# When the sync engine loads the next expert's weights: one wait for three matrices, or one for each

### Which function is being tuned?

```python
# x (128, 64, 256), adj (128, 64, 64); layernorm without gain
hidden = layernorm(x)
Wh = hidden @ W                                   # 256 x 256
e = leaky_relu(Wh @ a[:256] + (Wh @ a[256:]).swapaxes(1, 2), 0.2)
attention = softmax(where(adj > 0.5, e, -9e15), axis=1)
x = x + elu(attention @ Wh)

xt = layernorm(x).reshape(8192, 256)
top_vals, top_idx = top_k(xt @ Wg + bg, 2)        # of 8 experts
top_probs = softmax(top_vals)
for w1, w3, w2, g in experts:                     # 256x512, 256x512, 512x256
    h = silu(xt @ w1) * (xt @ w3)
    y = y + g[:, None] * (h @ w2)
x = x + y
```

### What does the change do?

Before, the sync engine waited once for the low part of matrix 2 of the expert before, and then issued three loads. Now each of the three loads has its own wait, for the low part of the same matrix. The first expert's loads wait for nothing, as before.

```diff
-            def load_weights(e):
+            def load_weights(e, first=False):
                 for m, v in enumerate((w1_v, w3_v, w2_v)):
+                    if not first:
+
+                        after(sp, wlo_ready, 3 * e - 2 + m)
                     sp.dma_start(wst[:, m, :].rearrange("p (k n) -> p k n", k=v.shape[2]),
                                  v[bass.ds(e, 1)].rearrange("e p k n -> (e p) k n")).then_inc(w_loaded, 16)
...
                 if k == -1:
-                    load_weights(0)
+                    load_weights(0, first=True)
                 if k % 2 == 0 and k > 0 and here.exists(NG):
-                    after(sp, wlo_ready, 3 * here.pair)
                     load_weights(here.pair)
```

### What did one profiled run look like?

One profiled execution on the slowest core, in us unless ns is written; L12 is line 12 of the kernel. 1 busy time (PEld: TensorE's weight loads), 2 busy tenths in 40 slices (PEclk: granted clock), 3 DMA queues, 4 the chain that ended last, 5 costly groups with the idle time before them and its releaser, 6 DMA issues.

```text
span 889.3 us, 23210 instructions
## 1 busy us (share of the span) xinstructions
PE 797.3 (90%) x6536; PEld 689.5 (78%) x6537; DVE 609.2 (68%) x1695; ACT 371.2 (42%) x744; POOL 490.3 (55%) x491
## 2 busy tenths in 40 slices
PE   7897789887765299999999999999999999999993
PEld 6676667675644188888998899889899988888982
DVE  5899988898978664666666566566575575566652
ACT  2675664664653042333433333233343343334330
POOL 4324887777876744545546355355455354455554
PEclk9999879799875599999999999999999999999997
DMA  6354485575453632323323223233233232233221
GB/s 168 108 169 149 133 255 179 140 244 181 118 192 118 225 121 84 103 84 113 105 80 93 86 87 99 66 91 105 78 107 93 61 117 80 78 97 113 77 66 60
DMA packets 76174, 105.02 MB, mean 118 GB/s; under 512 B 19534, under 2 KB 58574, under 8 KB 76114
## 3 DMA queue, kind: packets, MB, share of 16 engines
q1 hardware_dynamic: 56434, 52.63, 21.8%
q0 software_dynamic: 19104, 50.63, 16.8%
q10 hardware_dynamic: 576, 1.07, 0.3%
HBM read 60.58 MB, written 45.53 MB: 119 GB/s over the span
## 4 chain that ended last, share of the span: by engine, by line
PE 42%; DMA 19%; DVE 18%; issue 12%; POOL 3%; SPq 1%; POOLq 1%; ACT 1%; DVEq 1%; ACTq 0%
PE bank L1470 8%; PE bank L1471 8%; PE bank L1472 8%; DMA xs<-out_dram,yidx 8%; DMA wst<-in_L_ffn_W_dram 5%; PE bank L1497 4%; PE bank L1498 4%; PE bank L1499 4%; DMA out_dram<-xs,yidx 3%; DVE wmax L1036 3%; DVE wall L1052 3%; PE bank L1457 2%; POOL out_dram L651 2%; DVE uu L918 2%; DVE xs L1258 1%
## 5 line engine op out<-in xcount | busy, mean ns | idle before, releaser
L1470 PE MATMUL bank<-rows,wall 128*128 128x256 f16 (+1 forms) x1136 | 300.0, 268 | 0.8 <-DVE xs L1235 0.8
L1472 PE MATMUL bank<-rows,wall 128*128 128x256 f16 (+1 forms) x1136 | 299.8, 268 | 0.0
L1471 PE MATMUL bank<-rows,wall 128*128 128x256 f16 (+1 forms) x1136 | 299.8, 268 | 0.0
L651 POOL DMA_INDIRECT out_dram<-xs,yidx x128 | 129.7, 1013 | 160.2 <-DVE xs L1258 132.7
L790 ACT ACTIVATE exh<-xs 128x512 f16<-128x512 f32 (+1 forms) x142 | 86.4, 609 | 293.3 <-DVE xs L1235 293.3
L642 POOL DMA_INDIRECT xs<-out_dram,yidx x128 | 137.8, 1076 | 84.4 <-DMA out_dram<-xs,yidx 39.0
L589 POOL DMA_INDIRECT disp<-rows,idx x128 | 132.5, 1035 | 55.3 <-issue 41.5
L1258 DVE SCALAR_TENSOR_TENSOR xs<-bank,gate,xs 128x256 f32<-128x256 f32 (+1 forms) x142 | 65.3, 469 | 125.3 <-DMA xs<-out_dram,yidx 109.6
L1497 PE MATMUL bank<-wall,exh 128*128 x540 | 147.3, 273 | 0.6
L1498 PE MATMUL bank<-wall,exh 128*128 x540 | 147.3, 273 | 0.0
L1499 PE MATMUL bank<-wall,uu 128*128 x540 | 147.3, 273 | 0.0
(11 more groups left out here) (206 smaller groups left out, 1163.3 us busy)
## 6 DMA issues: line engine op xcount, KB each, us to landing
wst<-in_L_ffn_W_dram SPq DMA_DIRECT2D x24, 512.0 KB
x1s<-disp SPq DMA_DIRECT2D x36, 260.0 KB, 2.9
xs<-in_x_dram SPq DMA_DIRECT2D x16, 512.0 KB, 5.4
out_dram<-x1s SPq DMA_DIRECT2D x16, 512.0 KB, 6.1
whs<-disp SPq DMA_DIRECT2D x28, 260.0 KB
adjs<-in_adj_dram SPq DMA_DIRECT2D x16, 128.0 KB, 6.4
disp<-rows,idx POOLq DMA_INDIRECT x128, 4.0
xs<-out_dram,yidx POOLq DMA_INDIRECT x128, 2.8
```

Source lines behind the costliest of these rows:

```text
L651: v.indirect_dma_start(out_rows, bass.IndirectOffsetOnAxis(ap=tokens_of(t)[:, j:j + 1], axis=0), yr[t % 2][:, j, :], None, bounds_check=T - 1,
L1470: v.matmul(dst, hi, xh[:, k, :], start=(k == 0), stop=False)
L1471: v.matmul(dst, hi, xl[:, k, :], start=False, stop=False)
L1472: last = v.matmul(dst, lo, xh[:, k, :], start=False, stop=(k == KD - 1))
```

### How long did it take before?

| quantity | value |
|---|---|
| time, median of three | 890.2 us |
| profiled execution: its time, its span | 891.08 us, 889.3 us |
| TensorE busy | 797.3 us (90%) |
| VectorE busy | 609.2 us (68%) |
| GpSimd busy | 490.3 us (55%) |
| ScalarE busy | 371.2 us (42%) |
| VectorE busy between 126 and 159 us | 29.68 of 33 us |
| GpSimd busy between 126 and 159 us | 25.76 of 33 us |
| loads of a weight matrix | 24, of 512 KB each |

### Faster or slower?

The kernel now needs 1.2% less time.

The changed kernel takes 881.0 us (median of four, 880.12 to 884.13); the ratio to the kernel before is 0.9884, 95% interval 0.9856 to 0.9911. That is 9 to 10 us: the medians lie 9.2 us apart, and the ratio, which takes in a fourth execution of the kernel before, gives 10.3 us. The forecast was 882.7 us with a range of 879.5 to 888.

A forecast was written before the change was run, and what follows sets the result against it. VectorE was taken to set the first stage's pace; of its 9.5 us wait for weights, 7 to 8 us were to come through past GpSimd, the second stage unchanged: 890.2 - 7.5 = 882.7 us, range 879.5 to 888.

The forecast's parts named there:

- The third load lands early, so the wait disappears wholly: First stage, VectorE's reduction: third load lands near 145 us, three us before VectorE asks; minus 9.5 us at most.
- GpSimd's queue is nearly full, so 7 to 8 of the 9.5 us will come through: First stage, GpSimd's row stores: it can give up about 9 us, so 7 to 8 us of 9.5 pass through.
- The strongest other way: First stage: earlier weight transfers delay row stores and adjacency loads, GpSimd becomes pacemaker, VectorE's saving turns into waits; near 891 us.

The follow-up runs named there:

- second profile: The change as it is, unaltered, executed and profiled once more, against the kernel before: 881.05 us, ratio 0.9898 (0.9852 to 0.9943).

### Why was the prediction right, and where it was too careful?

**The main cause.** In the first stage VectorE sets the pace, and for six of the eight experts it stood idle until the next expert's weights had landed: 9.5 us in all before, none after. The kernel became 9 to 10 us faster (0.9884 of its time, interval 0.9856 to 0.9911). Between VectorE's reductions for the second and the eighth expert the kernel before took 198.9 us and the change, in its second profile, 189.0 us: without the wait of 9.5 us the two are alike within 0.4 us. The matrix stage that follows began 10.9 us earlier there (293.53 against 304.45 us). With the third matrix loaded later than before, VectorE's wait grew to 38.7 us and the kernel took 921.6 us: 29.2 us more wait, 31.4 us more time. The time follows this wait, up and down.

**"The third load lands early, so the wait disappears wholly": the wait did disappear.** The last of the three issues stays behind the third low part, but it is one matrix instead of three that VectorE then has to wait for. It was there when VectorE came to the reduction, 6.4 us after its issue in the pair looked at; how much earlier it landed, three us by the forecast, no trace shows. With only one matrix loaded early the wait was gone as well (882.5 us): two matrices land within 5.85 us of their issue, three needed 7.05. So it counts how much is left to load at the end, and when: with the third matrix alone, but issued late, VectorE waited more than ever. The Trainium skill, "DMA: Bandwidth & Descriptors", section "Rules for kernel authors", gives the general form: issue the DMA early, compute, and wait on its semaphore late. The trace agrees: the same bytes, the first of them issued 12.7 us ahead of the time at which VectorE was ready for them instead of 6.9, cost VectorE nothing. Taking the later loads away altogether (878.4 us) brought only 2.6 us more by the medians.

**"GpSimd's queue is nearly full, so 7 to 8 of the 9.5 us will come through": too careful.** This is the term of the sum that was mis-sized. The median fell by 9.2 us, in a second measurement by 10.4 us (891.4 to 881.05 us), where the forecast had 7.5 us. The intervals alone hardly part 7.5 from 9.5 us, but the stretch between VectorE's reductions for the second and the eighth expert, 9.9 us shorter in the second profile, does. That GpSimd is nearly full was true: its gaps between stores take 24.5 us of 167 after the change, 24.7 before. But the discount rested on no row. Its waits, 6.1 us for adjacency loads and 3.1 us for VectorE, were counted as about 9 us that it could give up, and that is nearly what it gave: in the second profile of the change 0.8 us of them is left, in the first, with its stretch at the lower clock, 6.5 us. The wait for adjacency loads fell along with the change itself: these loads stand behind the weights on the sync engine, and with the weights issued earlier their median from issue to landing went from 6.4 to 4.9 us (5.2 in the second profile). Whether the gain would have been smaller without this relief no run shows: in every run without VectorE's wait GpSimd's wait for adjacency loads was nearly gone too.

**The strongest other way, "the earlier transfers collide with the row stores and GpSimd becomes the pacemaker, near 891 us": did not happen.** GpSimd's wait for loads fell, as just told. The relief of GpSimd is not the cause of the gain either. With one adjacency load of each pair put ahead of the weights, GpSimd's wait for them was gone, and the kernel took 887.2 us; VectorE's wait for weights had fallen by 2.8 us in it, and that matches the 2.7 us by which the next stage began earlier. GpSimd then waited 9.2 us for VectorE in place of 3.1 us: it followed VectorE. With the third matrix late GpSimd's wait for adjacency loads was as small (0.7 us), and the kernel was the slowest of all.

**The chances.** The forecast drew a line at 1%, with 0.33 for faster than that and 0.63 for less. The gain is 1.2% by the first measurement and 1.0% by the second, and both intervals hold 1%: the time lies at the line, and the discount for GpSimd put the likeliest case a little below it.

**What stays open.** The gain measured (9.2 and 10.4 us by the medians of two measurements, 10.3 and 9.1 us by their ratios) agrees with the wait removed (9.5 us) within the intervals. With only one matrix early it was 7.7 us, with no loads after the first expert 11.8 us, though none of the three kernels has any wait for weights left; no run parts what else moves these times by 1 to 2 us.

### What carries over to other kernels?

When one buffer is refilled in parts, wait for each part's own reader: the consumer then waits for the last part only, and not for the whole block. Price such a change by the consumer's idle time in front of its wait, here 9.5 us in all, and not by the length of the transfers, here 7.05 us from issue to use in one of the six pairs. When another engine's spare time seems to limit the gain, look at what that spare time waits for: if it stands behind the transfer that is moved, it may be freed along with it.

### What did the runs show of the hardware that was not expected?

A wait put between transfers stays with the engine that issues them: the three issues on the sync engine went from 1.41 to 6.28 us, and the transfers behind them, the x load and the adjacency load, kept their order. The Trainium skill, "DMA: Bandwidth & Descriptors", section "Anatomy of one DMA — SWDGE (gpsimd) path", says that DMA engines do not wait on semaphores, the issuing sequencer does; these rows agree for the sync engine's queue. It cost nothing here because the next transfer, an x load, had a wait for VectorE of its own: it left at 141.37 us, 3.65 us after the last weight, and before the change it also left later than the weights, by 2.70 us.

A stretch at TensorE's lower clock can hide a gain in one profile. In the first profile of the change the granted clock was 0.50 (1.2 GHz) from 144 to 152 us and from 240 to 260 us; in the second it was 1.00 (2.4 GHz) and, between the two levels on average, 0.65 in the same stretches. Just before, from 140 to 144 us, TensorE was busy 3.16 of 4 us in the first profile, at 0.72, and all 4 us in the second, at 1.00. The eight small matmuls that put the adjacency into the bank take 1.97 us at the lower level, and 1.10 at the upper:

```profile
144.51 1.97 PE L1337 MATMUL bank<-ident,adjs 64*128 64x64 f32 x8
```

```profile
144.05 1.10 PE L1337 MATMUL bank<-ident,adjs 64*128 64x64 f32 x8
```

TensorE does not set the pace of this stage, but here ScalarE and then VectorE waited behind its slower work: from the reduction at 144.1 us to the next one was 36.67 us in the first profile and 33.21 us (144.62 to 177.83) in the second. The lower clock does not always cost this. In the second profile it was 0.50 from 136 to 140 us, and that pair took 31.30 us (113.32 to 144.62), as the one in the first profile did (31.31), where it was 0.70. That the clock is the cause is read from these two traces; no run sets it. The second stage began 5.65 us apart in two executions of the same code, over half of the gain that was being looked for.

The pair in which the loop of the first stage turns back is longer than the others in every trace, also where no weights are loaded (33.49 us from 144.81 to 178.30 us, against 31.29 us for the pair before). VectorE shows gaps of 0.38 and 1.24 us with no releaser there in the change's second profile, and the chain of waits has the loop's own line, 404, at 165.81 us, at the end of the second gap. This points to the loop; no run without it was made:

```profile
162.20 2.48 DVE L1054 SCALAR_TENSOR_TENSOR wall<-wst,sbits,wall 128x1024 f32 x2 [0.38 <-issue]
...
165.92 0.42 DVE L886 TENSOR_TENSOR ee<-bank,whs 128x256 f32<-128x256 f32 x1 [1.24 <-issue]
```
